# Two attentions and two expert layers on 8 cores: a reordered second attention and expert stage

## Chip, cores and metric

The kernel runs on one Trainium2 chip, on all 8 of its cores. Each core has its own 4 of the 32 sequences; all cores run the same program and exchange nothing. The metric is the device time in microseconds of the slowest core. The kernel before took 209.32 us (median of 3 runs, 209.30 to 210.14).

## What is computed

`x` is 32 x 128 x 128 and the context 32 x 77 x 96, in fp32. Four blocks follow one another, each with a residual; the first three act on a layer norm of x, and so does the fourth:

```python
x = x + xattn0(layernorm(x), ctx)   # 16 heads of 64, 77 keys, softmax, output projection Wo + bo
x = x + router_ffn(layernorm(x))    # 16 routed experts (top 4) and one shared
x = x + xattn1(layernorm(x), ctx)   # as xattn0, other weights
x = x + ffn1(layernorm(x))          # below
# ffn1, on h = layernorm(x): one-head attention, then 8 dense experts weighted by a softmax gate
h = h + softmax((h@Wq + bq) @ (h@Wk + bk).T / sqrt(128)) @ (h@Wv + bv) @ Wo + bo
y = sum_e softmax(h@Wg + bg)[e] * (relu(h @ W1[e] + b1[e]) @ W2[e] + b2[e])    # 128 -> 512 -> 128
ffn1 = h + y
```

## The kernel before

Five engine programs are written out by hand, each one in order, and semaphores tie them together: TensorE (PE), ScalarE (ACT), VectorE (DVE), GpSimd (POOL) and SyncE (SP, which issues all loads and stores). A value that needs fp32 accuracy is split into a high part (fp32r) and a low part (the rest), and a product is three matmuls (`split3`, lines 79 to 81): high by high, high by low, low by high. So each operand needs a rounding to the high part, mostly by ScalarE, and a subtraction for the low part, by VectorE or GpSimd.

**Second attention** (layer 1, from about 100 us of the span). Its 8 items are pairs of a batch and a half of the heads, worked through in slots k = 0 to 8. In slot k, TensorE transposes the softmax weights of item k-2 (`weights_T`, line 530), makes the scores of item k (lines 79 to 81 on `kp` and `xh`), runs what `x1_fill` adds, and multiplies the weights with the values (`attended`, line 550). Slots 5, 6 and the stretch behind slot 8 also hold the output projection (`projected`, line 580). VectorE sums the exponentials of item k-1 (line 1515), takes the reciprocal, then the maxima of item k (1502) and the differences (1509). ScalarE copies the transposed weights out (`weights_T`, 1149), rounds one piece of an expert weight (`w_hi`, 1115), copies the attended result (1154) and takes the exponentials of item k (1143). GpSimd scales by the reciprocal (`normed`, 1954) and subtracts one weight piece's low part (`w_lo`, 1947). The tokens of the batches come in two pairs: the first is normalised, transposed and split ahead of slot 0; of the second, `normalise(2, 1)` stands ahead of slot 0 on VectorE, the transposition `tokens_T(1, 1)` in slot 0 on TensorE, `tokens_hi(1, 1)` in slot 0 on ScalarE, `tokens_lo(1, 1)` (line 1487) in slot 1 on VectorE.

**Way out** (`f1_start`). The one-head attention of ffn1 for the first pair of batches is woven into the end of the second attention: transposition (`f1_tokens_T(0)`), queries and keys (`f1_qk`), values, scores, weights transposed (line 897) and attended. Six matmuls without a use (line 1017) stand ahead of the experts.

**Experts.** 32 steps s, four to a unit of work. `f1_up(s)` (two groups of three matmuls in the first 16 steps, 128x256 each; then one group of 128x512) makes the hidden values, ScalarE's `f1_relu` (1362) moves them out, `f1_hi` (1369, ScalarE) or a cast (1817, VectorE) rounds them, `f1_lo` (1819, VectorE) makes the low part, and `f1_down(s)` multiplies by the second weights, three steps behind `f1_up`. The first third has the second pair's attention woven in (`f1_tokens_T(1)` to `f1_gates_T(1)`). After each unit VectorE scales the unit's result by the gate (`f1_scale`, 1810) and GpSimd adds it to `acc` (2038). The last weight pieces, 12 to 15 of 16, get their low parts from GpSimd between the first additions (`w_lo(12 + 2 * u)`).

**End.** `f1_out` adds three terms in PSUM by matmuls with the identity (line 997): `acc` ahead of the last `f1_down`, the scaled result of the unit before the last, and that of the last (line 1884, in halves). VectorE adds this to x (1891) and SP stores each half.

The order of work is set by these lists alone; nothing is planned at run time. The excerpt below has the functions touched.

Of the kernel before, what the change touches and what calls it, by code (L numbers as in the profile page):

```python
# [23 lines left out]
P = 128  # L24
BANK = 512
NB = 32 // CORES
PAIR = 2
# [37 lines left out]
RESIDUAL_AT = (18, 22)  # L65

BANK1 = {"tokens": (7, 4), "qk": (1, 5), "v": (0, 6), "s": (2, 7), "wT": (3, 4), "o": (0, 5),
# [101 lines left out]
def network(nc, a, out):  # L169
    with ExitStack() as ctx:  # L170
# [237 lines left out]
        def _(pe):  # L408
# [145 lines left out]
            def projected(L, b, halves=(0, 1)):  # L554
# [12 lines left out]
                if b == 1:  # L567
                    pe.wait_ge(S["x_upd"], b)
                elif b % PAIR == 1:
                    pass  # L570
                elif L == 0:
                    pe.wait_ge(*((S["v_sb"], 8), (F["gate_sb"], 1))[b // PAIR])
                else:
                    pe.wait_ge(*((M["t_sb"], 3), (M["xT_sb"], 1))[b // PAIR])
# [242 lines left out]
            def x1_fill(k, ahead):  # L817
                if k == 0 and ahead:
                    tokens_T(1, 1)
                    keys_behind(7)  # L820
                    pe.wait_ge(X[1]["xnT_lo"], 1)
                    values(1, 6, values_bank(1, 6))
                if k == 2 and ahead:
                    pe.wait_ge(X[1]["xnT_lo"], NPAIR)
                    values(1, 7, values_bank(1, 7))
# [4 lines left out]
                if ahead:  # L830
                    if k == 8:
                        f1_tokens_T(0)
                    return
# [4 lines left out]
                if k == 3:  # L838

                    pe.wait_ge(LD["small1"], 16 * len(f1_small))  # L840
                    pe.wait_ge(X[1]["v_sb"], ITEMS)
# [10 lines left out]
            def f1_tokens_T(pr):  # L852
                pe.wait_ge(LN["xn"], NB * 3 + PAIR * (pr + 1))
                if pr == 0:
                    pe.wait_ge(X[1]["x_upd"], PAIR)
# [6 lines left out]
            def f1_qk(pr):  # L862
# [3 lines left out]
                if pr == 0:  # L866
# [3 lines left out]
                    pe.wait_ge(X[1]["sub"], ITEMS - 1)  # L870
# [4 lines left out]
                split3(T, bank(BANK1["qk"][pr], P, PW), qk_h[:, 0:P], qk_l[:, 0:P], xh[:, ts], xl[:, ts])  # L875
                split3(T, bank(BANK1["qk"][pr], P, PW, PW), qk_h[:, P:], qk_l[:, P:], xh[:, ts], xl[:, ts]).then_inc(M["qk_psum"], 1)

# [106 lines left out]
            def f1_out(n):  # L984


                if n == 0:
                    pe.wait_ge(M["acc"], E1 - 2 + LEAD)
                    pe.wait_ge(M["gb_sb"], E1)
                elif n == 1:  # L990
                    pe.wait_ge(M["scaled"], E1 - 1)
                src = (acc, part[:, (E1 - 2) % 2], part[:, (E1 - 1) % 2])[n]
                for pr in range(NPAIR):
                    if n == 2:
                        pe.wait_ge(M["scaled"], E1 + pr)
                    for _, b, bs in batches(pr):
                        last = T.matmul(bank(4 + b, P, P), src[:, bs], ident[:], start=n == 0, stop=n == 2)
                    if n == 2:
                        last.then_inc(M["yo_psum"], 1)

            def f1_start():
# [3 lines left out]
                projected(1, 2, (0,))  # L1005
# [13 lines left out]
            def f1():  # L1019
# [6 lines left out]
                f1_qk(1)  # L1026
                f1_v(1)
                f1_down(0)
# [13 lines left out]
                f1_up(7)  # L1042
                f1_logits(1)
                f1_spread(0)
                f1_down(5)
# [10 lines left out]
                for s in range(12, CI + LAG1):  # L1056
# [7 lines left out]
                    if s == CI + LAG1 - 2:  # L1064
                        f1_out(0)
                f1_out(1)
                f1_out(2)


# [38 lines left out]
        def _(act):  # L1108
# [47 lines left out]
            def slot(L, k, before_exp, after_exp):  # L1156
                if 2 <= k < ITEMS + 2:
                    weights_T(L, k - 2)
                before_exp(k)
                if 2 <= k < ITEMS + 2 and attended_on_act(L, k - 2):  # L1160
# [116 lines left out]
            def x1_before(k):  # L1277
                if k == 0:
                    tokens_hi(1, 1)

                    act.wait_ge(F["x_upd"], NPAIR)
                if k == 3:
                    values(1, 7, values_bank(1, 7))
# [12 lines left out]
            def x1_after(k):  # L1296
                if k == 0:
                    keys(1, 7, KEYS1_BANK[7])
                    values(1, 6, values_bank(1, 6))
                if k == 8:  # L1300
# [15 lines left out]
            def f1_queries(pr):  # L1316
# [3 lines left out]
                for i, dst in enumerate((qT1, kT1)):  # L1320
                    S_.activation(dst[:, pr * PW:(pr + 1) * PW], bank(BANK1["qk"][pr], P, PW, i * PW), ACT.Identity,
# [758 lines left out]
```

## Time and profile before

| | us |
|---|---|
| median of 3 runs (lowest, highest) | 209.32 (209.30, 210.14) |
| the profiled execution, whole | 209.44 |
| its span, slowest core (5) | 207.7 |
| spans of the 8 cores | 206.3 to 207.7 |

The span runs from the first to the last instruction of a core; 1.74 us of the profiled execution lie around it. A time in a row is counted from the start of the span. "Busy" is the time in which at least one instruction of an engine was in flight; matmuls overlap, and a busy TensorE can still lose time between groups. PEclk is the clock granted to TensorE as a share of full speed.

### The profile page before, as it was taken

The numbers are of one execution on the slowest core, as the hardware profiler recorded it, in microseconds if no ns is written. First come the engines' busy times: TensorE is split into PE (matmuls) and PEld (weight loads), VectorE is DVE, ScalarE is ACT, GpSimd is POOL, SyncE is SP. The second block draws the span as 40 slices with busy tenths as digits, with TensorE's granted clock in tenths as the row PEclk, the third lists the DMA queues.
The fourth block names the chain that finished last, engine by engine and source line by source line (L and its number), as shares of the span: only waits on it lengthen the run. The fifth ranks groups of instructions, "written<-read, shape, count | busy, mean of one in ns | idle before, by whom it ended". The sixth has DMA issues, their size and how long they took to land.

```text
span 207.7 us, 3932 instructions; the slowest of 8 cores (206.3 to 207.7 us)
## 1 busy us (share of the span) xinstructions
PE 193.8 (93%) x1396; PEld 159.8 (77%) x1396; DVE 157.1 (76%) x329; ACT 133.7 (64%) x261; POOL 78.9 (38%) x99
## 2 busy tenths in 40 slices
PE   6888989999999998999988999899987999999994
PEld 2578867789898885657866899699887999678884
DVE  0178978777875898895996856855597789999973
ACT  2266937655751699664658976763777799867840
POOL 0012545255241022670645886773200028933300
PEclk9999999999999999999999999999999999999999
DMA  5999590000041000000123230323100000000001
GB/s 73 221 245 175 203 226 0 5 0 5 0 143 62 0 3 0 0 2 0 43 85 116 101 103 6 101 75 94 36 0 2 3 0 0 3 2 0 0 0 51
DMA packets 15417, 11.33 MB, mean 55 GB/s; under 512 B 3573, under 2 KB 13359, under 8 KB 15399
## 3 DMA queue, kind: packets, MB, share of 16 engines
q1 hardware_dynamic: 15399, 11.10, 20.5%
q8 instruction: 11, 0.18, 0.4%
q14 instruction: 7, 0.06, 0.1%
HBM read 10.83 MB, written 0.26 MB: 53 GB/s over the span
## 4 chain that ended last, share of the span: by engine, by line
PE 60%; DVE 16%; ACT 13%; issue 4%; DMA 3%; POOL 1%; SPq 0%; ACTq 0%; DVEq 0%
PE banks L79 10%; PE banks L80 8%; PE banks L81 8%; PE banks L550 8%; PE banks L580 7%; PE banks L530 5%; ACT f_h L1362 3%; DMA raw<-in_L_xattn_Wq 3%; DVE f_hl L1819 2%; DVE kp_l L1563 2%; DVE x_prob L1509 2%; ACT x_pT L1149 2%; DVE x_mx L1502 2%; PE banks L474 2%; PE banks L641 1%
## 5 line engine op out<-in xcount | busy, mean ns | idle before, releaser
L1954 POOL TENSOR_TENSOR x_prob<-x_prob,x_ri 128x308 f32<-128x308 f32 x32 | 21.7, 699 | 25.6 <-DVE x_ri L1517 25.5
L1819 DVE TENSOR_TENSOR f_hl<-f_h,f_hh 128x512 fp32r<-128x512 f32 x32 | 28.2, 890 | 3.2 <-ACT f_hh L1369 2.6
L1362 ACT ACTIVATE f_h<-banks,f_cols 128x256 f32<-128x256 f32 (+1 forms) x48 | 24.5, 547 | 7.4 <-PE banks L81 7.0
L2038 POOL TENSOR_TENSOR f_acc<-f_acc,f_part 128x256 f32<-128x256 f32 (+1 forms) x10 | 10.9, 1092 | 31.9 <-ACT f_acc L1417 21.7
L79 PE MATMUL banks<-f_hh,f_w_h 128*128 128x256 f32 (+1 forms) x58 | 20.4, 351 | 1.6 <-DVE f_hl L1819 1.0
L1149 ACT COPY x_pT<-banks 77x512 f32<-77x512 f32 x32 | 17.0, 582 | 7.0 <-PE banks L530 6.8
L79 PE MATMUL banks<-xh,f_w_h 128*128 128x256 f32 (+1 forms) x58 | 20.2, 348 | 0.6 <-ACT f_h L1224 0.4
L1947 POOL TENSOR_TENSOR f_w_l<-raw,f_w_h 128x512 fp32r<-128x512 f32 x14 | 18.6, 1327 | 3.7 <-ACT f_w_h L1115 3.0
L80 PE MATMUL banks<-xl,f_w_h 128*128 128x256 f32 (+1 forms) x58 | 19.3, 333 | 0.0
L80 PE MATMUL banks<-f_hl,f_w_h 128*128 128x256 f32 (+1 forms) x58 | 19.3, 332 | 0.0
L81 PE MATMUL banks<-f_hh,f_w_l 128*128 128x256 f32 (+1 forms) x58 | 19.2, 331 | 0.0
L81 PE MATMUL banks<-xh,f_w_l 128*128 128x256 f32 (+1 forms) x58 | 19.2, 331 | 0.0
L550 PE MATMUL banks<-x_pT,v 77*64 77x128 f32 x256 | 17.5, 279 | 1.6 <-ACT x_pT L1149 1.6
L530 PE MATMUL banks<-ident,x_prob 128*77 128x128 f32 x128 | 17.4, 276 | 0.9 <-POOL x_prob L1954 0.7
L550 PEld LDWEIGHTS banks<-x_pT,v 77*64 77x64 f32 x256 | 13.6, 136 | 5.6 <-ACT x_pT L1149 3.4
L530 PEld LDWEIGHTS banks<-ident,x_prob 128*77 128x77 f32 x128 | 14.5, 147 | 3.2 <-POOL x_prob L1954 2.6
L580 PE MATMUL banks<-wo,x_oT 128*128 128x128 f32 x128 | 16.5, 280 | 0.0
L580 PEld LDWEIGHTS banks<-wo,x_oT 128*128 128x128 f32 x128 | 15.1, 192 | 1.0 <-issue 1.0
L1502 DVE TENSOR_REDUCE x_mx<-banks 128x8 f32<-128x616 f32 x16 | 12.6, 785 | 4.0 <-PE banks L81 3.9
L79 PEld LDWEIGHTS banks<-f_hh,f_w_h 128*128 128x128 f32 x58 | 10.9, 188 | 5.8 <-DVE f_hl L1819 2.7
L1515 DVE TENSOR_REDUCE x_rs<-x_prob 128x8 f32<-128x616 f32 x16 | 12.5, 784 | 3.6 <-ACT x_prob L1143 3.5
L1143 ACT ACTIVATE x_prob<-x_prob 128x616 f32<-128x616 f32 x16 | 11.5, 719 | 4.7 <-DVE x_prob L1509 4.6
(245 smaller groups left out, 499.7 us busy)
## 6 DMA issues: line engine op xcount, KB each, us to landing
raw<-in_L_ffn_W SPq DMA_DIRECT2D x8, 512.0 KB, 4.4
wo<-in_L_xattn_Wo SPq DMA_DIRECT2D x2, 512.0 KB, 7.7
raw<-in_L_xattn_Wv SPq DMA_DIRECT2D x2, 384.0 KB, 7.1
raw<-in_L_xattn_Wq SPq DMA_DIRECT2D x2, 256.0 KB, 7.0
f_h<-in_L_ffn_up_w SPq DMA_DIRECT2D x1, 512.0 KB, 9.3
f_h<-in_L_ffn_down_w SPq DMA_DIRECT2D x1, 512.0 KB, 5.5
raw<-in_L_xattn_Wq SPq DMA_DIRECT2D x1, 512.0 KB, 5.9
raw<-in_L_xattn_Wk SPq DMA_DIRECT2D x2, 192.0 KB, 6.0
```

Of the source, the lines that this page charges most:

```text
L79: pe.matmul(out, a_hi, b_hi, start=first, stop=False)
L80: pe.matmul(out, a_hi, b_lo, start=False, stop=False)
L81: return pe.matmul(out, a_lo, b_hi, start=False, stop=last)
L530: last = T.transpose(bank(4 + odd, NK, P, m * P), prob[:, j % 3, HALF * odd + m], ident[:])
L550: last = T.matmul(ps[DH * odd:DH * (odd + 1), at:at + P], v[:, b, h * DH:(h + 1) * DH], pT[:, j % 2, HALF * odd + m], start=True, stop=True)
L580: last = T.matmul(bank(WO_BANK[b], P, P), oT[:, c, b % PAIR], wo[L][:, c * P:(c + 1) * P], start=c == 0, stop=c == NCH - 1)
L1149: S_.copy(pT[:, j % 2, HALF * odd:HALF * (odd + 1)].rearrange("k m t -> k (m t)"), bank(4 + odd, NK, BANK)).then_inc(X[L]["t_sb"], 1)
L1362: last = S_.activation(h1[:, s % RING1, hs], bank(s % 2, P, hs.stop - hs.start, hs.start), ACT.Relu, bias=cols[:, c:c + 1])
L1502: x_steps[L].link(V.tensor_reduce(mx[:, j % 2].rearrange("p (o m) -> p o m", o=2), sim_ps(j), AX_X, ALU.max))
L1819: V.tensor_tensor(hl1[:, b], h1[:, b], hh1[:, b].bitcast(F32), ALU.subtract).then_inc(M["h_lo"], 1)
L1947: G.tensor_tensor(lo[0:rows, ws], raw[0:rows, s, piece * BANK:(piece + 1) * BANK], hi[0:rows, ws].bitcast(F32), ALU.subtract).then_inc(RAW ...
L1954: G.tensor_tensor(prob[:, j % 3, hs], prob[:, j % 3, hs], ri[:, j % 2, hs].unsqueeze(2).broadcast_to([P, HALF, NK]), ALU.mult).then_inc(X[ ...
```

## The change

On TensorE, `values(1, 7)` goes from slot 2 to slot 0, ahead of slot 1, and `tokens_T(1, 1)` the other way. `normalise(2, 1)` and `tokens_lo(1, 1)` go from ahead of slot 0 and from the middle of slot 1 to the ends of slots 1 and 2 on VectorE, `tokens_hi(1, 1)` to slot 2 on ScalarE (which copies `values(1, 7)` in slot 0 instead of slot 3), and GpSimd's `bias_added(1, 1)` to its turn 2. ScalarE copies the weights of item 0 in slot 1, ahead of that slot's exponentials. The first half of `projected(1, 2)` goes from behind `f1_scores(0)` into slot 8, ahead of the last but one `attended`. Queries and keys get a bank each, and VectorE adds the bias of the first keys. In the experts' first third the lists of TensorE, ScalarE and VectorE are reordered. The low parts of pieces 12 to 15 go to VectorE, after steps 13, 16, 20 and 24. At the end VectorE adds the two last units' results, and the identity matmuls of one of three terms go away.

```diff
+PIECES_AT = (13, 16, 20, 24)
-BANK1 = {"tokens": (7, 4), "qk": (1, 5), "v": (0, 6), "s": (2, 7), "wT": (3, 4), "o": (0, 5),
+BANK1 = {"tokens": (0, 4), "q": (1, 5), "k": (3, 5), "v": (0, 6), "s": (2, 7), "wT": (3, 4), "o": (0, 5),
 # TensorE, projected
-                    pe.wait_ge(*((M["t_sb"], 3), (M["xT_sb"], 1))[b // PAIR])
+                    pe.wait_ge(M["t_sb"], 3)
 # TensorE, x1_fill
                 if k == 0 and ahead:
-                    tokens_T(1, 1)
                     keys_behind(7)
...
                     values(1, 6, values_bank(1, 6))
+                    values(1, 7, values_bank(1, 7))
                 if k == 2 and ahead:
-                    pe.wait_ge(X[1]["xnT_lo"], NPAIR)
-                    values(1, 7, values_bank(1, 7))
+                    pe.wait_ge(X[1]["v_sb"], ITEMS)
+                    tokens_T(1, 1)
...
                         f1_tokens_T(0)
+                        projected(1, 2, (0,))
 # TensorE, f1_tokens_T(0) and f1_qk(0)
-                    pe.wait_ge(X[1]["x_upd"], PAIR)
+                    pe.wait_ge(X[1]["sub"], ITEMS - 1)
...
-                    pe.wait_ge(X[1]["sub"], ITEMS - 1)
+                    pe.wait_ge(X[1]["sub"], ITEMS)
 # TensorE, the end
-            def f1_out(n):
...
+            def f1_out_sum():
+                pe.wait_ge(M["acc"], E1 - 2 + LEAD)
+                pe.wait_ge(M["gb_sb"], E1)
+                for b in range(NB):
+                    T.matmul(bank(4 + b, P, P), acc[:, b * P:(b + 1) * P], ident[:], start=True, stop=False)
+            def f1_out(pr):
+                pe.wait_ge(M["scaled"], E1 + 1 + 2 * pr)
+                for _, b, bs in batches(pr):
+                    last = T.matmul(bank(4 + b, P, P), part[:, (E1 - 1) % 2, bs], ident[:], start=False, stop=True)
+                last.then_inc(M["yo_psum"], 1)
 # TensorE, f1_start and f1
                 f1_scores(0)
-                projected(1, 2, (0,))
                 attended(1, ITEMS - 1)
...
                 f1_qk(1)
+                f1_down(0)
                 f1_v(1)
-                f1_down(0)
...
                 f1_up(7)
+                f1_down(5)
                 f1_logits(1)
                 f1_spread(0)
-                f1_down(5)
...
-                    if s == CI + LAG1 - 2:
-                        f1_out(0)
-                f1_out(1)
-                f1_out(2)
+                f1_out_sum()
+                for pr in range(NPAIR):
+                    f1_out(pr)
 # ScalarE, slot
-                if 2 <= k < ITEMS + 2:
+                if 2 <= k < ITEMS + 2 and (L, k) != (1, 2):
                     weights_T(L, k - 2)
                 before_exp(k)
+                if (L, k) == (1, 1):
+                    weights_T(1, 0)
...
 # ScalarE, f1
                 f1_hi(4)
+                f1_weights_T(1)
+                f1_relu(5)
                 w_hi(10)
-                f1_relu(5)
-                f1_weights_T(1)
                 w_hi(11)
                 f1_hidden(1)
                 f1_relu(6)
+                f1_hidden_sb(1)
                 f1_hi(6)
-                f1_hidden_sb(1)
 # VectorE, x1_fill
+                if k == 1:
+                    normalise(2, 1)
+                if k == 2:
+                    tokens_lo(1, 1)
...
                 if k == 8:
+                    f1_keys()
                     f1_values(0)
 # VectorE, f1
                 f1_lo(0)
+                f1_lo(1)
                 f1_values(1)
+                f1_gates(0)
                 f1_bias2_rows()
-                f1_gates(0)
-                f1_lo(1)
                 f1_maxima(1)
...
                 f1_gates_lo(0)
-                w_lo(10)
                 f1_lo(4)
                 f1_hidden(1)
+                w_lo(10)
                 f1_lo(5)
...
                     f1_lo(s)
+                    if s in PIECES_AT:
+                        w_lo(12 + PIECES_AT.index(s))
...
                     V.tensor_tensor(part[:, (E1 - 1) % 2, ts], bank(2 + (E1 - 1) % 2, P, PW, pr * PW), gb[:, (E1 - 1) % 2, ts],
                                     ALU.mult).then_inc(M["scaled"], 1)
+                    dve.wait_ge(M["scaled"], E1 + 2 * pr)
+                    V.tensor_tensor(part[:, (E1 - 1) % 2, ts], part[:, (E1 - 1) % 2, ts], part[:, (E1 - 2) % 2, ts],
+                                    ALU.add).then_inc(M["scaled"], 1)
 # GpSimd
-                if u < 2:
-                    w_lo(12 + 2 * u)
-                    w_lo(13 + 2 * u)
```

## Rows read from the trace of the kernel before

**Rows 1.** Page, part 1: busy us (share of the span) and instructions of each engine.

```profile
PE 193.8 (93%) x1396; PEld 159.8 (77%) x1396; DVE 157.1 (76%) x329; ACT 133.7 (64%) x261; POOL 78.9 (38%) x99
```

**Rows 2.** Windows, three stretches: length, then busy (instructions) per engine, PEclk, DMA share, GB/s.

```profile
114.20:134.20 20.00, 19.03 (x187) 16.65 (x187) 14.40 (x29) 14.87 (x31) 15.17 (x20) 1.00 0.26 81
144.95:162.80 17.85, 15.42 (x121) 14.32 (x121) 13.90 (x38) 13.86 (x36) 1.60 (x2) 1.00 0.06 18
...
183.10:201.30 18.20, 18.18 (x78) 14.76 (x79) 16.92 (x26) 13.36 (x22) 4.88 (x4) 1.00 0.00 0
```

**Rows 3.** Timeline engine by engine, way in: start, us, engine, line, operation, [idle before <- releaser].

```profile
106.70 1.36 POOL L1954 TENSOR_TENSOR x_prob<-x_prob,x_ri 128x308 f32<-128x308 f32 x2 [3.44 <-DVE x_ri L1517]
107.20 0.41 DVE L1487 TENSOR_TENSOR xl<-banks,xh 128x256 fp32r<-128x256 f32 x1
107.45 1.32 PE L530 MATMUL banks<-ident,x_prob 128*77 128x128 f32 x8
109.19 0.72 ACT L1143 ACTIVATE x_prob<-x_prob 128x616 f32<-128x616 f32 x1 [2.08 <-DVE x_prob L1509]
109.81 1.05 ACT L1149 COPY x_pT<-banks 77x512 f32<-77x512 f32 x2
...
114.26 1.09 PE L550 MATMUL banks<-x_pT,v 77*64 77x128 f32 x16 [0.29 <-ACT x_pT L1149]
```

**Rows 4.** Timeline engine by engine, way out, 134 to 141 us.

```profile
134.18 1.09 PE L550 MATMUL banks<-x_pT,v 77*64 77x128 f32 x16 [0.76 <-ACT x_pT L1149]
137.10 1.06 ACT L1149 COPY x_pT<-banks 77x512 f32<-77x512 f32 x2
138.77 1.09 PE L550 MATMUL banks<-x_pT,v 77*64 77x128 f32 x16
140.01 0.42 DVE L1771 TENSOR_TENSOR f_att<-f_att,f_sinv 128x256 f32<-128x256 f32 x1
140.79 0.38 PE L897 MATMUL banks<-ident,f_att 128*128 128x128 f32 x2
```

**Rows 5.** Waits of TensorE, 144.9 to 168.4 us: who waited for whom, total, times, longest.

```profile
PE banks L904 <- ACT f_attT L1331: 0.7, 1, 0.7
PE banks L917 <- ACT xT L1341: 0.7, 1, 0.7
PE banks L79 <- DVE f_hl L1819: 0.7, 1, 0.7
PE banks L79 <- issue: 0.3, 1, 0.3
```

**Rows 6.** Timeline of VectorE at 150 us: `f1_values(1)` and the idle time before it.

```profile
150.03 0.42 DVE L1756 TENSOR_TENSOR f_v<-banks,f_vo 128x256 f32<-128x256 f32 x1 [1.08 <-PE banks L883]
```

**Rows 7.** Timeline engine by engine, experts: weight pieces, low parts, an addition, two matmul groups' starts.

```profile
156.51 0.69 DVE L1729 TENSOR_TENSOR f_w_l<-raw,f_w_h 128x512 fp32r<-128x512 f32 x1 [0.39 <-ACT f_w_h L1115]
...
168.66 0.69 DVE L1819 TENSOR_TENSOR f_hl<-f_h,f_hh 128x512 fp32r<-128x512 f32 x1 [0.23 <-ACT f_hh L1369]
...
171.69 1.30 POOL L1947 TENSOR_TENSOR f_w_l<-raw,f_w_h 128x512 fp32r<-128x512 f32 x1
171.79 1.76 DVE L1819 TENSOR_TENSOR f_hl<-f_h,f_hh 128x512 fp32r<-128x512 f32 x1 [0.65 <-ACT f_hh L1369]
...
178.21 0.39 PE L79 MATMUL banks<-xh,f_w_h 128*128 128x512 f32 x1
...
183.12 0.50 PE L79 MATMUL banks<-f_hh,f_w_h 128*128 128x512 f32 x1
...
190.98 1.67 POOL L2038 TENSOR_TENSOR f_acc<-f_acc,f_part 128x512 f32<-128x512 f32 x1 [3.23 <-DVE f_part L1810]
```

**Rows 8.** Timeline of VectorE, the end.

```profile
200.84 0.69 DVE L1819 TENSOR_TENSOR f_hl<-f_h,f_hh 128x512 fp32r<-128x512 f32 x1
...
203.10 0.76 DVE L1884 TENSOR_TENSOR f_part<-banks,f_gb 128x256 f32<-128x256 f32 x2 [0.98 <-PE banks L81]
204.44 0.87 DVE L1891 TENSOR_TENSOR x<-x,banks 128x256 f32<-128x256 f32 x2 [0.58 <-PE banks L997]
```

More of the change, by code:

```diff
@@ L840, in x1_fill @@
                     pe.wait_ge(LD["small1"], 16 * len(f1_small))
-                    pe.wait_ge(X[1]["v_sb"], ITEMS)
+                    pe.wait_ge(X[1]["xnT_lo"], NPAIR)
                     T.transpose(bank(7, P, CI + 2), rows1[:], ident[0:CI + 2, 0:CI + 2])
@@ L874, in f1_qk @@
                 ts = slice(pr * PW, (pr + 1) * PW)
-                split3(T, bank(BANK1["qk"][pr], P, PW), qk_h[:, 0:P], qk_l[:, 0:P], xh[:, ts], xl[:, ts])
-                split3(T, bank(BANK1["qk"][pr], P, PW, PW), qk_h[:, P:], qk_l[:, P:], xh[:, ts], xl[:, ts]).then_inc(M["qk_psum"], 1)
+                split3(T, bank(BANK1["q"][pr], P, PW), qk_h[:, 0:P], qk_l[:, 0:P], xh[:, ts], xl[:, ts])
+                split3(T, bank(BANK1["k"][pr], P, PW, PW), qk_h[:, P:], qk_l[:, P:], xh[:, ts], xl[:, ts]).then_inc(M["qk_psum"], 1)
             def f1_v(pr):
@@ L982, in f1_spread @@
                 last.then_inc(M["gb_psum"], 1)
-            def f1_out(n):
[L987 to L999, printed above, removed]
+            def f1_out_sum():
[8 more added lines that the diff above has]
+                last.then_inc(M["yo_psum"], 1)
             def f1_start():
@@ L1278, in x1_before @@
                 if k == 0:
+                    act.wait_ge(F["x_upd"], NPAIR)
+                if k == 2:
                     tokens_hi(1, 1)
-                    act.wait_ge(F["x_upd"], NPAIR)
                 if k == 3:
-                    values(1, 7, values_bank(1, 7))
                     act.wait_ge(LD["small1"], 16 * len(f1_small))
@@ L1299, in x1_after @@
                     values(1, 6, values_bank(1, 6))
+                    values(1, 7, values_bank(1, 7))
                 if k == 8:
@@ L1319, in f1_queries @@
                     act.wait_ge(M["t_sb"], 1)
-                for i, dst in enumerate((qT1, kT1)):
-                    S_.activation(dst[:, pr * PW:(pr + 1) * PW], bank(BANK1["qk"][pr], P, PW, i * PW), ACT.Identity,
-                                  bias=cols[:, CI + i:CI + i + 1]).then_inc(M["qk_sb"], 1)
+                S_.activation(qT1[:, pr * PW:(pr + 1) * PW], bank(BANK1["q"][pr], P, PW), ACT.Identity,
+                              bias=cols[:, CI:CI + 1]).then_inc(M["qk_sb"], 1)
+                if pr == 1:
+                    S_.activation(kT1[:, PW:], bank(BANK1["k"][1], P, PW, PW), ACT.Identity,
+                                  bias=cols[:, CI + 1:CI + 2]).then_inc(M["qk_sb"], 1)
             def f1_exps(pr):
@@ L1539, in slot @@
                     keys_lo(1, 7, KEYS1_BANK[7])
-                    tokens_lo(1, 1)
                 if k < ITEMS and (L, k) != (0, 1):
@@ L1757, in f1_values, with f1_keys @@
                                 vo1[:, P:].unsqueeze(1).broadcast_to([P, PAIR, P]), ALU.add).then_inc(M["v_sb"], 1)
+            def f1_keys():
+                dve.wait_ge(M["qk_psum"], 1)
+                dve.wait_ge(M["t_sb"], 1)
+                V.tensor_tensor(kT1[:, 0:PW], bank(BANK1["k"][0], P, PW, PW), cols[:, CI + 1:CI + 2].broadcast_to([P, PW]),
+                                ALU.add).then_inc(M["qk_sb"], 1)
             def f1_maxima(pr):
@@ L1829, in x1_fill @@
                     return
+                if k == 1:
+                    normalise(2, 1)
+                if k == 2:
+                    tokens_lo(1, 1)
                 if k == 6:
@@ L1881, in f1 @@
                 dve.wait_ge(M["gb_sb"], E1)
+                dve.wait_ge(M["acc"], E1 - 2 + LEAD)
                 for pr in range(NPAIR):
@@ L1914, in _ @@
             tokens_lo(1, 0)
-            normalise(2, 1)
             keys_lo(1, 5, KEYS1_BANK[5])
@@ L2002, in _ @@
                 rstds(2, pr)
-            for pr in range(NPAIR):
-                bias_added(1, pr)
+            bias_added(1, 0)
             for k in range(1, ITEMS + 1):
@@ L2011, in _ @@
                 w_lo(k - 1)
+                if k == 2:
+                    bias_added(1, 1)
                 if k == 6:
```

## Prediction

> **What bounds the kernel now.** I read the page's busy shares first: TensorE is busy for 193.8 of 207.7 us [rows 1]. So the end can only move by what TensorE still loses between groups, and the next question is where it loses that. The windows answer it by stage [rows 2]: from 183.10 to 201.30 it is busy for 18.18 of 18.20 us, and in the attention's slots from 114.20 for 19.03 of 20.00; in the experts' first third (144.95 to 162.80) it lacks 2.43 of 17.85. In all three the granted clock is 1.00, the level of 2.4 GHz. Then I read the waits of TensorE in that third [rows 5], and last the timeline of each engine at the places that the change touches, because an engine's own list says what stands ahead of a late instruction. The reader is to see that the kernel is bound by TensorE nearly everywhere, with a few waits of 0.3 to 0.8 us for an in-order engine that was busy with something else. A reordering is worth the waits that it closes, and no more.
>
> The profiled execution took 209.44 us, 1.74 more than its span and 0.12 above the median of 209.32. The sum is made against 209.44, and 0.12 is taken off at the end.
>
> **Way in.** Removed from ahead of VectorE's maxima of item 1 is one subtraction of 0.41 us [rows 3]; `normalise(2, 1)` left the queue ahead of slot 0, where the maxima wait for TensorE's scores anyway, so that is taken at nothing. The exponentials of item 1 started at 109.19 and had waited for VectorE [rows 3]. By the subtraction alone they would start 0.3 to 0.4 sooner. But ScalarE now has to copy the weights of item 0 ahead of them. GpSimd's scaling ends at 106.70 + 1.36 = 108.06, TensorE's eight transpositions at 107.45 + 1.32 = 108.77, and the second copy, half of 1.05, then ends near 109.3. So the exponentials start at 109.3, some 0.1 later than before. The copies themselves end 1.5 us sooner than 109.81 + 1.05 = 110.86, and `attended` of item 0 with them. That doesn't reach the end: the next exponentials hang on VectorE's sums of item 1 and its differences of item 2, which follow the exponentials of item 1, and at 114.26 TensorE waited for copies that stand behind those next exponentials [rows 3]. From there it has hardly a gap [rows 2]. Added waits: behind `tokens_T(1, 1)`, which now waits for the moved normalisation, stands `attended` of item 0, and that has over a microsecond to spare; `tokens_lo(1, 1)` fills VectorE's wait for exponentials; `bias_added(1, 1)` lands in GpSimd's list, which has 4.83 of 20.00 us free in the slots behind [rows 2]. `values(1, 7)` fills TensorE's wait in slot 0. Term: **+0.1**; bounds -0.4 (the subtraction's length, if the copies don't hold the exponentials) and +0.3 (half a copy more on the path).
>
> No load moves. The loads of pieces 12 to 15 wait for the low parts of pieces 6 to 9, which stay where they are, so no transfer starts later; SP's stores wait for x alone.
>
> **Way out.** The last but one `attended` waited 0.76 us for ScalarE's copies [rows 4]. The first half of `projected(1, 2)` goes into that wait and out of the way of the last `attended`, which started at 138.77 although its copies ended at 137.10 + 1.06 = 138.16. So it comes 0.6 sooner. The next wait is VectorE's: the weights of the one-head attention are ready at 140.01 + 0.42 = 140.43, and TensorE turned to them at 140.79 [rows 4]. They don't get ready sooner, as scores and maxima keep their places, so of 0.6 only about 0.3 is left, and it is passed through the second half of the projections to the experts' start. VectorE's share in the bias (`f1_keys`) frees ScalarE by one instruction, but the copies behind it then wait for TensorE's transpositions: nothing. Term: **-0.3**; bounds 0 (the half takes up to 0.3 longer than the wait that it fills) and -0.6.
>
> **Experts' first third.** TensorE's named waits sum to 2.4 us [rows 5]. One by one:
> - `f1_down(1)` waits 0.7 for its low part. VectorE had idled 1.08 ahead of `f1_values(1)` [rows 6]; the subtraction of step 1 (0.69 [rows 7]) and its shorter cast now stand there. The wait goes. What is late next is `f1_down(2)`: its low part stays behind the maxima, and of the 0.9 that TensorE comes sooner VectorE makes good only a part, since its 1.08 are filled but not emptied of work. I leave 0.4 there, an estimate of about half the wait removed.
> - `f1_attended(1)` waits 0.7 for ScalarE's copy, which stood behind a weight piece and a relu. Both now follow it: it goes.
> - `f1_logits(1)` waits 0.7 for a ScalarE copy behind a rounding; the copy moves ahead and `f1_down(5)` fills the rest: it goes. What is late next is `f1_down(4)`: the low part of piece 10 now follows `f1_hidden(1)` and a rounding that moved back too. I leave 0.4.
> - The 0.3 in front of `f1_qk(1)` stays, while `f1_down(0)` fills a short gap of about 0.2 ahead of `f1_v(1)`.
>
> So 2.4 + 0.2 becomes 0.3 + 0.4 + 0.4 = 1.1, and two groups fewer restart from a standstill. I allow 0.2 for each: a group's first matmul takes 0.50 after a wait against 0.39 within a run [rows 7], and the tail of the matmul before counts as busy. 2.6 - 1.1 + 0.4 = 1.9, and another 0.1 where `f1_bias2` met a short wait. Term: **-2.0**; bounds -1.0 (each new wait 0.7, as long as those removed, and no restart saved) and -2.8 (all go).
>
> **Four low parts by VectorE.** Alone, a low part of a step takes VectorE 0.69; beside GpSimd's piece of 1.30 it took 1.76 [rows 7], 1.07 more. VectorE's own piece takes 0.69 [rows 7]. So per piece VectorE loses 0.69 and gets 1.07 back, 1.5 us over four, and GpSimd's additions start earlier. What this is worth is read from TensorE: from the start at 178.21 to that at 183.12 lie five groups of three 128x512 matmuls and one gate matmul. At the pace of the packed stretch, 18.18 / 78 = 0.233 each [rows 2], these 16 take 3.73, and they took 4.91. The 1.2 over are VectorE's lateness. Two of the pieces go to where VectorE is busy for 16.92 of 18.20 [rows 2]: 1.38 more than fills the 1.28 left, but a low part is used three steps after its `f1_up`, so 0.1 is hidden. Term: **-1.2**; bounds 0 and -1.4.
>
> **End.** The last `f1_down` loses the identity matmuls ahead of it, but its low part is ready only at 200.84 + 0.69 = 201.53 [rows 8], so it comes some 0.5 sooner, and VectorE's first product moves from 203.10 to 202.57. Behind it, one after the other, now stand product, sum, product, sum: 0.46 + 0.34 + 0.46 + 0.41 (the product rows of rows 8 for the pairs, a sum taken like a product), until 204.24. TensorE's last four matmuls and the last sum follow (204.9, then 0.42): 205.3, as the 204.44 + 0.87 = 205.31 of before. Term: **0**; bounds -0.4 (a shorter pair) and +0.2.
>
> Sum: 0.1 - 0.3 - 2.0 - 1.2 + 0 = -3.4; 209.44 - 3.4 = 206.04, and less 0.12 **205.9 us**.
>
> **Rivals.** (1) The low parts gain nothing: VectorE stays the late one around 180 us. For it speak its 16.92 of 18.20; against it the 1.07 that a piece on GpSimd cost. 205.9 + 1.2 = 207.1. The Trainium skill, "Perfetto Trace Analysis", section "Optimizing Scalar/DVE Operations", says that moving work between VectorE and GpSimd might not help, as they share an SBUF read port. By that rule the time would be this rival's; the 1.76 beside 0.69 agrees that they get in each other's way.
>
> (2) The first third's waits only move: ScalarE and VectorE are busy 13.86 and 13.90 of 17.85 there [rows 2], and each of TensorE's waits comes back at the next group. 205.9 + 2.0 = 207.9.
>
> (3) Neither counts: the reordered lists meet the same chain, and only the way out is left, 209.3 + 0.1 - 0.3 = 209.1.
>
> (4) Slower: each of VectorE's pieces meets one of GpSimd's additions and waits it out, 0.69 + 1.67 [rows 7] = 2.36. Four are 9.4; relief of 4 x 1.07 = 4.3 and idle time of 1.3 leave 3.9 of stall in TensorE behind step 13, on top of the 207.1 of rival 1: 211.0. It makes the kernel slower than before from about 1.95 a piece (2.2 more stall than room). Against it: the additions are as many as before, and each holds up one instruction of VectorE, piece or not.
>
> **How the numbers follow.** Forecast 0.58, with 204.9 to 206.8 as its own range; rival 1 0.17, rival 2 0.15, rival 3 0.06, rival 4 0.04. 0.5% (1.05 us) is about what a measurement of this kernel can tell from no change; the line is at 208.3. The forecast and rivals 1 and 2 lie below it: faster 0.90. Rival 3 is the same, 0.06; rival 4 slower, 0.04. The range goes from 204.6 (the terms' lower bounds together give -5.6, but they are unlikely to meet, so about 1.3 below the forecast) to 207.6, over rival 1 and into rival 2; rivals 3 and 4 and half of rival 2 are left out, 0.18.
>
> **What would show it.** Right: in the waits of TensorE between `f1_up(0)` and `f1_up(8)` none for `attT` or the `xT` copy ahead of the logits, and new ones of under half a microsecond at `f1_down(2)` and `f1_down(4)`; `f1_up(8)` some 2.3 us earlier; VectorE's low parts behind step 11 at 0.7 unless an addition runs; GpSimd's weight pieces gone behind 170 us; no gap of TensorE between step 15 and step 20; the exponentials of item 1 near 109.3. Wrong: a granted clock below 1.00 anywhere, gaps of TensorE behind a low part in the packed stretch, `f1_up(0)` not before 144.9, or the last `f1_down` not followed by the four instructions of VectorE as timed.

## The result and the profile after

The changed kernel took 206.38 us (median of 4 runs, 205.76 to 207.6) where the kernel before, run beside it, took 209.37: a ratio of 0.9852, with an interval from 0.982 to 0.9885. Run again later it took 206.17 (6 runs) beside 209.78: 0.9847, from 0.9822 to 0.9873. The profiled execution took 205.76 us with a span of 203.9.

The page, first the busy shares, then the group of VectorE's low parts of the steps (32 instructions; busy us, mean ns; idle time before them), and last the same group on the page of the kernel before:

```profile
PE 192.9 (95%) x1388; PEld 159.8 (78%) x1388; DVE 157.0 (77%) x336; ACT 133.4 (65%) x260; POOL 74.1 (36%) x95
...
L1826 DVE TENSOR_TENSOR f_hl<-f_h,f_hh 128x512 fp32r<-128x512 f32 x32 | 22.8, 721 | 2.1 <-ACT f_hh L1370 1.3
...
L1819 DVE TENSOR_TENSOR f_hl<-f_h,f_hh 128x512 fp32r<-128x512 f32 x32 | 28.2, 890 | 3.2 <-ACT f_hh L1369 2.6
```

Set beside [rows 1], TensorE does nearly the same work in a shorter span. VectorE has seven instructions more and is busy as long as before: the four pieces are new there, and the low parts of the steps, which took 28.2 us in the kernel before, take 22.8.

The windows from `f1_up(0)` to `f1_up(8)` and of the packed stretch (length, busy time of PE, PEld, DVE, ACT, POOL, granted clock, DMA share, GB/s), and the waits of TensorE from 140 us to the end:

```profile
144.41:160.31 15.90, 14.96 (x122) 14.32 (x121) 13.26 (x35) 13.22 (x34) 1.61 (x2) 1.00 0.04 13
180.00:198.00 18.00, 17.90 (x78) 14.21 (x77) 16.95 (x26) 12.95 (x22) 5.53 (x4) 1.00 0.00 0
```

```profile
PE banks L80 <- DVE f_w_l L1729: 0.4, 1, 0.4
PE banks L80 <- DVE f_hl L1826: 0.3, 1, 0.3
PE banks L80 <- issue: 0.3, 1, 0.3
```

The window that was 17.85 long and lacked 2.43 [rows 2] is 15.90 long and lacks 0.94. Of the three waits of 0.7 [rows 5] none is left; the two named waits that are left for VectorE are new. The timeline of TensorE says where:

```profile
152.96 0.39 PE L80 MATMUL banks<-f_hh,f_w_h 128*128 128x256 f32 x1 [0.28 <-DVE f_hl L1826]
...
157.41 0.36 PE L80 MATMUL banks<-f_hh,f_w_h 128*128 128x256 f32 x1 [0.41 <-DVE f_w_l L1729]
```

These are `f1_down(2)` and `f1_down(4)`, the two places at which the prediction left 0.4 each.

**A measure by stage.** The times of whole runs spread by one to two us, and differences of a few tenths drown in that. The traces show where the spread lies: VectorE's first sum of x ahead of the second attention starts between 95.8 and 100.0 us, by core and by execution, ahead of all that the change touches. Counted from the start of that sum, the marks of one kernel agree on all 8 cores within 0.13 us. So each kernel below is also read by these stretches, as medians over its 8 cores, in us: **in** to the exponentials of item 1; **slots** from there to `f1_up(0)` (it holds the way out); **third** to the bias matmuls (`f1_bias2`, gates times the second biases); **unit 3** from these to the spread for the fifth unit (`f1_spread`, the matmuls that spread a unit's gates over all rows); **units 4 to 6** to the spread for the eighth; **end** to VectorE's last instruction.

| kernel | in | slots | third | unit 3 | units 4 to 6 | end | all |
|---|---|---|---|---|---|---|---|
| before | 11.52 | 35.73 | 22.86 | 14.79 | 15.75 | 7.01 | 107.66 |
| changed | 11.62 | 35.53 | 20.88 | 13.91 | 15.36 | 7.14 | 104.42 |
| changed, pieces back | 11.62 | 35.53 | 20.87 | 14.78 | 15.75 | 7.14 | 105.69 |
| changed, third back | 11.62 | 35.54 | 22.85 | 13.91 | 15.36 | 7.13 | 106.40 |
| before, pieces only | 11.51 | 35.75 | 22.85 | 13.91 | 15.35 | 6.97 | 106.34 |
| before, third only | 11.51 | 35.75 | 20.88 | 14.78 | 15.75 | 7.01 | 105.69 |
| changed, end back | 11.61 | 35.53 | 20.86 | 13.91 | 15.36 | 6.96 | 104.24 |
| changed, way out back | 11.62 | 35.71 | 20.87 | 13.92 | 15.35 | 7.14 | 104.62 |

The change takes 3.24 us off: third -1.98, pieces -0.88 and -0.39, slots -0.20, in +0.10, end +0.13 (each rounded). "Back" means that this part of the change is undone. The kernels with the end or the way out back ran once each, as did those of three experiments below (exponentials first, third tuned, end in another order); they are read by the stretches alone. One of the ten executions with the pieces alone, at 222.89 us and with a granted clock of 0.86 on two cores, was in a slower state, and the ratio given for that kernel leaves it out.

### The profile page after: what moved, and what is told of

It reads as the page before. It is cut to its first block, busy times and chain, and to the rows that moved or that the text cites. A ratio compares the mean times of both kernels' runs of the same rounds, so it can differ in the third digit from the quotient of the medians.

```text
span 203.9 us, 3919 instructions; the slowest of 8 cores (203.0 to 203.9 us)
## 1 busy us (share of the span) xinstructions
PE 192.9 (95%) x1388; PEld 159.8 (78%) x1388; DVE 157.0 (77%) x336; ACT 133.4 (65%) x260; POOL 74.1 (36%) x95
## 4 chain that ended last, share of the span: by engine, by line
PE 72%; DVE 14%; ACT 7%; issue 2%; POOL 2%; ACTq 0%; DVEq 0%
PE banks L80 14%; PE banks L81 11%; PE banks L82 11%; PE banks L581 7%; PE banks L551 7%; PE banks L531 6%; PE banks L416 3%; DVE kp_l L1563 2%; PE banks L475 2%; DVE x_prob L1510 2%; PE banks L642 1%; DVE x_mx L1503 1%; PE banks L450 1%; ACT x_pT L1146 1%; PE banks L462 1%
## 5 line engine op out<-in xcount | busy, mean ns | idle before, releaser
L2056 POOL TENSOR_TENSOR f_acc<-f_acc,f_part 128x256 f32<-128x256 f32 (+1 forms) x10 | 11.7, 1174 | 35.1 <-ACT f_acc L1418 19.8
L1826 DVE TENSOR_TENSOR f_hl<-f_h,f_hh 128x512 fp32r<-128x512 f32 x32 | 22.8, 721 | 2.1 <-ACT f_hh L1370 1.3
L1131 ACT CAST kp_h<-banks 128x616 fp32r<-128x616 f32 x16 | 10.8, 677 | 5.0 <-PE banks L82 4.8
```

Source lines behind the costliest of these rows:

```text
L1826: V.tensor_tensor(hl1[:, b], h1[:, b], hh1[:, b].bitcast(F32), ALU.subtract).then_inc(M["h_lo"], 1)
```

## The experiments

### The four low parts, undone and alone

Theory: they are worth 1.2 us and nothing else hangs on them. Rival: they gain nothing (rival 1), or only together with the reordered third.

```diff
-PIECES_AT = (13, 16, 20, 24)
+PIECES_AT = ()
 # GpSimd, behind the additions of units 0 and 1
+                if u < 2:
+                    w_lo(12 + 2 * u)
+                    w_lo(13 + 2 * u)
```

> The changed kernel with the low parts of pieces 12 to 15 given back to GpSimd, all else as changed. My theory: beside a piece on GpSimd a step's low part takes VectorE 1.1 to 1.8 us instead of 0.69, TensorE gets late between steps 15 and 20 and loses 1.2 us there: about 1.2 us slower than the changed kernel (206.4 to 207.6), with a gap of TensorE at a low part (line 1826's tile) and the distance from the first matmul of f1_down(8) to that of f1_down(17) back from 13.6 to 14.8 us. Rival (the pieces gain nothing): within 0.3 us of the changed kernel and that distance at 13.6.

The same lines the other way round, put into the kernel before:

> The kernel before with only the four low parts moved from GpSimd to VectorE. My theory: f1_down(8) to f1_down(17) shrinks from 14.8 to 13.6 us, and the whole from 209.4 to 208.2, whether the first third is reordered or not. Rival: no change, as VectorE takes on 4 x 0.69 of work; or a gain only together with the reordered third.

Undone, the whole stretch gets 1.27 longer; alone, it gets 1.32 shorter, in the same two stretches and nowhere else. By device time the kernel without them stands at 0.9915 of before (0.9884 to 0.9946), that with them alone at 0.9962 (0.9935 to 0.9989), which is 0.8 us where the stretch shows 1.32. Rival 1 falls, and the parts add up. The timelines say why. In the kernel with the pieces back on GpSimd, GpSimd, VectorE and TensorE:

```profile
176.07 1.48 POOL L1964 TENSOR_TENSOR f_w_l<-raw,f_w_h 128x512 fp32r<-128x512 f32 x1
177.84 1.43 POOL L1964 TENSOR_TENSOR f_w_l<-raw,f_w_h 128x512 fp32r<-128x512 f32 x1 [0.28 <-ACT f_w_h L1112]
...
176.44 1.67 DVE L1826 TENSOR_TENSOR f_hl<-f_h,f_hh 128x512 fp32r<-128x512 f32 x1
178.03 0.68 DVE L1817 TENSOR_TENSOR f_part<-banks,f_gb 128x512 f32<-128x512 f32 x1
178.63 1.19 DVE L1826 TENSOR_TENSOR f_hl<-f_h,f_hh 128x512 fp32r<-128x512 f32 x1
...
180.73 1.12 DVE L1826 TENSOR_TENSOR f_hl<-f_h,f_hh 128x512 fp32r<-128x512 f32 x1
...
178.16 0.39 PE L80 MATMUL banks<-f_hh,f_w_h 128*128 128x256 f32 x1 [0.31 <-DVE f_hl L1826]
...
179.88 0.50 PE L80 MATMUL banks<-f_hh,f_w_h 128*128 128x512 f32 x1
...
181.90 0.50 PE L80 MATMUL banks<-f_hh,f_w_h 128*128 128x512 f32 x1
```

Each low part that meets a piece ends some 0.55 us after it: 176.44 + 1.67 = 178.11 behind 177.55, and 178.63 + 1.19 = 179.82 behind 179.27. The product of 178.03, whose first operand comes from a bank, lies wholly beside the second piece and takes its usual 0.68. The Trainium skill, "SBUF — State Buffer", section "Who interferes with whom", says that a VectorE instruction with two SBUF inputs contends with a GpSimd instruction that reads SBUF, and its section "Summary: rules for kernel authors" that the second one to issue is blocked until the first finishes. The first five rows agree, the unharmed product with its one SBUF input included.

The rest of the rows show what this costs TensorE. `f1_down` waits for its step's low part, and three of its groups start 0.05 us behind the end of one: at 178.16 behind 178.11, at 179.88 behind 179.82, and at 181.90 behind 180.73 + 1.12 = 181.85. Only the first wait is long enough for the trace to name it. Matmul by matmul beside the changed kernel, TensorE falls back by 0.58, 0.29 and 0.40 us at these three groups. That is the whole 1.27; up to the last `f1_down` no other group shifts by more than 0.05.

In the changed kernel, VectorE's four pieces, and GpSimd's additions that the last three of them meet:

```profile
171.99 0.68 DVE L1729 TENSOR_TENSOR f_w_l<-raw,f_w_h 128x512 fp32r<-128x512 f32 x1
...
175.59 1.23 DVE L1729 TENSOR_TENSOR f_w_l<-raw,f_w_h 128x512 fp32r<-128x512 f32 x1
...
181.55 1.23 DVE L1729 TENSOR_TENSOR f_w_l<-raw,f_w_h 128x512 fp32r<-128x512 f32 x1
...
187.51 1.78 DVE L1729 TENSOR_TENSOR f_w_l<-raw,f_w_h 128x512 fp32r<-128x512 f32 x1
...
175.02 2.40 POOL L2056 TENSOR_TENSOR f_acc<-f_acc,f_part 128x256 f32<-128x256 f32 x2 [3.50 <-DVE f_part L1817]
181.11 2.26 POOL L2056 TENSOR_TENSOR f_acc<-f_acc,f_part 128x256 f32<-128x256 f32 x2 [3.69 <-DVE f_part L1817]
187.07 1.67 POOL L2056 TENSOR_TENSOR f_acc<-f_acc,f_part 128x512 f32<-128x512 f32 x1 [3.69 <-DVE f_part L1817]
```

Three of four pieces do meet an addition, as rival 4 had it, and the four take 4.92 us in place of 2.76. But 187.51 + 1.78 = 189.29 is 0.55 behind the addition's end at 188.74: a piece pays what is left of the addition, not all of it. And VectorE gets back 28.2 - 22.8 = 5.4 us of its low parts (the kernel with the pieces back has 28.2 again, that with the pieces alone 22.8). Its busy time doesn't change; what changes is where it is late. With the pieces on GpSimd the lateness heaps up where they run (the one of 171.79 in [rows 7] and the two above); on VectorE two of them stand at 181 and 187, where the three steps between `f1_up` and `f1_down` cover them.

### The first third, undone and alone

Theory: its reordering is worth 2.0 us. Rival 2: its waits only move on.

```diff
 # TensorE
-                f1_down(0)
                 f1_v(1)
+                f1_down(0)
...
-                f1_down(5)
                 f1_logits(1)
                 f1_spread(0)
+                f1_down(5)
 # ScalarE
-                f1_weights_T(1)
-                f1_relu(5)
                 w_hi(10)
+                f1_relu(5)
+                f1_weights_T(1)
...
-                f1_hidden_sb(1)
                 f1_hi(6)
+                f1_hidden_sb(1)
 # VectorE
                 f1_lo(0)
-                f1_lo(1)
                 f1_values(1)
-                f1_gates(0)
                 f1_bias2_rows()
+                f1_gates(0)
+                f1_lo(1)
...
+                w_lo(10)
                 f1_lo(4)
                 f1_hidden(1)
-                w_lo(10)
```

> The changed kernel with the three lists of the experts' first third as before, all else as changed. My theory: TensorE's waits of 0.7 for attT, for the xT copy ahead of the logits and for the low part at f1_down(1) come back, and f1_up(0) to f1_up(8) takes 17.9 us instead of 15.9: about 2.0 us slower than the changed kernel (206.4 to 208.4). Rival (those waits only move, and something else made the stage shorter): less than 0.7 us slower.

The same lines the other way round, put into the kernel before:

> The kernel before with only the lists of the experts' first third reordered. My theory: f1_up(0) to f1_up(8) takes 15.9 us instead of 17.9 and the whole goes from 209.4 to 207.4, with the gap of 1.2 us around 180 us still there. Rival: the time won in the third is given back by f1_down(17), because GpSimd's pieces and VectorE's lateness stay where the weight loads put them: under 1 us gained in all.

Undone, the third takes 22.85 again; alone, 20.88. Nothing is given back behind it. By device time the first stands at 0.9953 of before (0.9925 to 0.9982), the second at 0.9941 (0.9914 to 0.9968). That second gain, 0.6%, is less than the stretch's 1.97 us (0.9%); the stretch is the finer measure, as the starts ahead of it scatter.

### Way in: the copies ahead of the exponentials

Theory: the exponentials of item 1 start later than before because ScalarE's copies of item 0 stand ahead of them. Rival: they hang on VectorE.

```diff
-                if (L, k) == (1, 1):
-                    weights_T(1, 0)
...
                     exps(L, k)
+                if (L, k) == (1, 1):
+                    weights_T(1, 0)
```

> The changed kernel with ScalarE's copies of item 0's weights put behind the exponentials of item 1, still in slot 1. All times from the start of VectorE's first sum into x ahead of the second attention. My theory: these copies hold the exponentials of item 1 back by 0.4 us (start at 11.62 in the changed kernel, 11.52 before), and the slots behind follow VectorE's chain: the exponentials start near 11.2, the attended of item 1 near 16.3 instead of 16.65, and the experts start (47.15) up to 0.35 sooner. Rival: something later binds (TensorE's own work in slots 3 to 7), and the experts' start moves by less than 0.1.

In the changed kernel, ScalarE's timeline:

```profile
107.77 1.24 ACT L1146 COPY x_pT<-banks 77x512 f32<-77x512 f32 x2 [0.55 <-PE banks L531]
108.91 0.71 ACT L1140 ACTIVATE x_prob<-x_prob 128x616 f32<-128x616 f32 x1
```

In this experiment:

```profile
109.18 0.72 ACT L1140 ACTIVATE x_prob<-x_prob 128x616 f32<-128x616 f32 x1 [1.25 <-DVE x_prob L1510]
109.80 1.05 ACT L1146 COPY x_pT<-banks 77x512 f32<-77x512 f32 x2
```

The first pair shows exponentials with no idle time ahead of them, right behind the copies; in the second ScalarE has been idle for 1.25, and they wait for VectorE's differences. Counted from the first sum, they come at 11.18 in place of 11.62, and `f1_up(0)` at 46.76 in place of 47.15: nearly all of it goes through to the experts, so the way in is a path, and it lost 0.1 where 0.3 was to be had.

### The two new waits of the third

Theory: low parts that are late by an instruction or two cause them, and four swaps close them. Rival: what comes sooner waits again behind them.

```diff
 # TensorE
-                f1_hidden_T(1)
                 f1_down(4)
+                f1_hidden_T(1)
 # ScalarE
-                f1_relu(5)
                 w_hi(10)
+                f1_relu(5)
 # VectorE
-                f1_bias2_rows()
-                f1_maxima(1)
                 f1_lo(2)
+                f1_maxima(1)
+                f1_bias2_rows()
...
-                f1_hidden(1)
                 w_lo(10)
+                f1_hidden(1)
```

> The changed kernel with the two new waits of the first third taken on: piece 10 is rounded ahead of relu 5 and its low part made ahead of f1_hidden(1), TensorE runs f1_down(4) ahead of f1_hidden_T(1), and VectorE makes the low part of step 2 ahead of the maxima, the bias rows behind them. My theory: the waits of 0.4 and 0.3 us of the changed kernel, at f1_down(4) and f1_down(2), close, and f1_up(0) to the bias matmuls takes 20.2 to 20.5 us instead of 20.88. Rival: the later f1_hidden_T(1) makes the logits late instead, and nothing is won (20.8 or more).

The first spread, ahead of `f1_up(8)`, comes 0.36 sooner (62.36 in place of 62.72), but the bias matmuls come at 68.02 as before, and VectorE's last instruction only 0.15 sooner. The waits of TensorE from 140 us on, and the timeline of TensorE at the bias and of VectorE:

```profile
PE banks L967 <- issue: 0.3, 1, 0.3
PE banks L80 <- issue: 0.3, 1, 0.3
PE banks L80 <- DVE f_hl L1826: 0.2, 1, 0.2
```

```profile
165.95 0.28 PE L82 MATMUL banks<-xh,f_w_l 128*128 128x256 f32 x1
166.57 0.47 PE L967 MATMUL banks<-f_gT,f_b_h 72*128 72x512 f32 x1 [0.34 <-issue]
...
165.33 0.69 DVE L1826 TENSOR_TENSOR f_hl<-f_h,f_hh 128x512 fp32r<-128x512 f32 x1
166.05 0.42 DVE L1810 TENSOR_TENSOR f_gT<-banks,f_gT 8x256 fp32r<-8x256 f32 x1
```

The bias matmul of 166.57 follows the end of VectorE's `f1_gates_lo(1)` at 166.47, which stood behind a step's low part. So here rival 2's way did happen, on a small scale: the wait moved to the next group that needs VectorE, and the 0.36 was gone there. The 0.14 that comes back behind the bias was not followed further. Both of the old waits are gone; the 0.2 that is left for a low part is new and stands one step later, at `f1_down(3)`.

### The end and the way out, undone

```diff
 # end back: TensorE, with the old f1_out
...
+                    if s == CI + LAG1 - 2:
+                        f1_out(0)
...
-                f1_out_sum()
-                for pr in range(NPAIR):
-                    f1_out(pr)
+                f1_out(1)
+                f1_out(2)
 # VectorE
-                    dve.wait_ge(M["scaled"], E1 + 2 * pr)
-                    V.tensor_tensor(part[:, (E1 - 1) % 2, ts], part[:, (E1 - 1) % 2, ts], part[:, (E1 - 2) % 2, ts],
-                                    ALU.add).then_inc(M["scaled"], 1)
```

> The changed kernel with the end as before: three terms summed by TensorE, none by VectorE. My theory: the two ends are worth the same; from the last gate matmul of TensorE to VectorE's last sum 7.14 us in the changed kernel becomes 6.97 to 7.05 (7.01 before, 6.97 with the pieces alone moved). Rival (the new end saves matmuls and so time): 7.3 or more.

```diff
 # way out back: TensorE, slot 8, then f1_start
-                        projected(1, 2, (0,))
...
                 f1_scores(0)
+                projected(1, 2, (0,))
                 attended(1, ITEMS - 1)
```

> The changed kernel with the first half of the third projection put back behind f1_scores(0). My theory: the last attended comes about 0.5 us later again, and the experts start 0.15 to 0.3 us later than the 47.15 us (from VectorE's first sum into x) of the changed kernel. Rival: the way out is bound by VectorE's softmax alone, and the start moves by less than 0.05.

The old end is 0.18 shorter (6.96 against 7.14), so the new one costs that. The old way out is 0.18 longer (35.71 against 35.53 in the slots). Only the place of the projection's first half is undone here; the banks and VectorE's `f1_keys` stay as changed.

### The end in another order, and all together

```diff
 # VectorE: both products, then both sums
                 for pr in range(NPAIR):
...
                                     ALU.mult).then_inc(M["scaled"], 1)
-                    dve.wait_ge(M["scaled"], E1 + 2 * pr)
+                for pr in range(NPAIR):
+                    ts = slice(pr * PW, (pr + 1) * PW)
+                    dve.wait_ge(M["scaled"], E1 + pr)
 # TensorE
-                pe.wait_ge(M["scaled"], E1 + 1 + 2 * pr)
+                pe.wait_ge(M["scaled"], E1 + 2 + pr)
```

> The changed kernel with VectorE's four last instructions ahead of the output reordered: both products, then both sums, instead of product, sum, product, sum. In the changed kernel the stretch from the last spread to the last sum of VectorE takes 7.14 us, and 6.96 with the old end. Theory: the new end is longer because each sum waits out the end of the product right ahead of it on the same engine, and that price is paid twice in a row; with the other product between them the stretch takes 6.85 to 7.0. Rival: four instructions in a row on VectorE are the price whatever their order, because the old end left two of them to TensorE: 7.1 to 7.2. Nothing changes ahead of the last spread (97.28 us from the start of the second attention's first sum).

VectorE's last instructions in the changed kernel, then in this one:

```profile
198.79 0.42 DVE L1899 TENSOR_TENSOR f_part<-banks,f_gb 128x256 f32<-128x256 f32 x1 [0.46 <-PE banks L82]
199.25 0.42 DVE L1902 TENSOR_TENSOR f_part<-f_part 128x256 f32<-128x256 f32 x1
199.59 0.41 DVE L1899 TENSOR_TENSOR f_part<-banks,f_gb 128x256 f32<-128x256 f32 x1
200.04 0.42 DVE L1902 TENSOR_TENSOR f_part<-f_part 128x256 f32<-128x256 f32 x1
200.47 0.42 DVE L1909 TENSOR_TENSOR x<-x,banks 128x256 f32<-128x256 f32 x1
201.27 0.42 DVE L1909 TENSOR_TENSOR x<-x,banks 128x256 f32<-128x256 f32 x1 [0.37 <-PE banks L997]
```

```profile
198.85 0.76 DVE L1899 TENSOR_TENSOR f_part<-banks,f_gb 128x256 f32<-128x256 f32 x2 [0.45 <-PE banks L82]
199.52 0.75 DVE L1904 TENSOR_TENSOR f_part<-f_part 128x256 f32<-128x256 f32 x2
200.74 0.87 DVE L1911 TENSOR_TENSOR x<-x,banks 128x256 f32<-128x256 f32 x2 [0.47 <-PE banks L997]
```

An instruction that needs the one right ahead of it (it waits for its semaphore) starts 0.46 after that (198.79 to 199.25), one that doesn't 0.34 (199.25 to 199.59). In pairs, the four take 1.42 in place of 1.67, and the end takes 6.99, about the 6.96 of the old end. So all but 0.03 of the price was the order.

Together with the exponentials first and the four swaps, and with the bias matmuls moved too:

```diff
-                f1_bias2()
                 f1_down(8)
+                f1_bias2()
```

> The changed kernel with four further moves together: the exponentials of item 1 ahead of ScalarE's copies of item 0 (alone it gave 0.39), the four swaps in the first third that close the waits for low parts (alone 0.15), the bias matmuls behind f1_down(8) instead of ahead of it, and both products ahead of both sums at the end. From the start of the second attention's first sum to the last instruction of VectorE the changed kernel takes 104.42 us. Theory: the tuned third gave its 0.36 back at the bias matmuls alone, so with these moved it is kept, and the sum is 104.42 - 0.39 - 0.36 - 0.2 (end) = 103.5, 0.9 less than the changed kernel in time, a ratio to before of about 0.981. Rival: the wait moves on to the next group behind the bias (f1_down(9) or the spread of unit 2), and the third keeps 0.15: 103.7; if the end gains nothing either, 103.9.

> The changed kernel once more, beside the run above on the same chip. Theory: 104.4 from the start of the second attention's first sum to the last instruction of VectorE, within 0.05, and a ratio to before of 0.982 to 0.989, as it was measured; what varies from execution to execution lies ahead of that first sum. Rival: the stretch itself varies by some tenths, and the parts weighed at 0.1 to 0.2 in the other runs are not to be told from it.

The combined kernel takes 103.58 from the first sum, 0.84 less than the changed kernel, which gave 104.42 again. The in and end stretches are those of the single experiments (11.18 and 7.00). From `f1_up(0)` to the spread for the fifth unit it takes 34.46, against 34.78 in the changed kernel and 34.63 with the swaps alone: the 0.36 of the swaps is kept but for 0.04. By device time it took 205.6 us (5 runs, 205.38 to 205.77), 0.9811 of before (0.9786 to 0.9836); the changed kernel beside it 206.17 (205.94 to 207.1). No run of the one reaches into the runs of the other, though the two intervals overlap. It is the fastest of all kernels here. Its waits of TensorE from 138 us on show no bias any more:

```profile
PE banks L997 <- DVE f_part L1904: 0.3, 1, 0.3
PE banks L551 <- ACT x_pT L1146: 0.3, 1, 0.3
PE banks L80 <- issue: 0.3, 1, 0.3
PE banks L983 <- ACT f_acc L1418: 0.2, 1, 0.2
PE banks L80 <- DVE f_hl L1826: 0.2, 1, 0.2
```

The new 0.2 for `f_acc`, the spread of unit 2 behind ScalarE's copy of the bias result, is the rival's wait at the next group, but smaller than what was won.

## Why the prediction was right, and where not

Its sum was -3.4 us; the stretch shows -3.24. Of the half microsecond between 205.9 and 206.38, 0.16 is this; the rest lies outside the stretch, where the executions scatter. Term by term:

- **Way in** (+0.1): +0.10. The exponentials stand behind the copies, as argued from GpSimd's scaling and TensorE's transpositions. The lower bound of -0.4, "if the copies don't hold the exponentials", is nearly what putting them behind gave: 11.18 against 11.52, -0.34.
- **Way out** (-0.3): -0.20 in the slots (-0.18 when undone alone). Mis-sized. The wait of 0.76 [rows 4] was filled, but by 0.98 us of projection (132.93 to 133.91), and the last `attended` and the weights' transposition now wait, the first for ScalarE's copies, the second for weights that VectorE has ready at 139.73 + 0.42 = 140.15:

```profile
132.93 1.06 PE L581 MATMUL banks<-wo,x_oT 128*128 128x128 f32 x8
133.91 1.09 PE L551 MATMUL banks<-x_pT,v 77*64 77x128 f32 x16
...
137.94 1.09 PE L551 MATMUL banks<-x_pT,v 77*64 77x128 f32 x16 [0.27 <-ACT x_pT L1146]
...
139.73 0.42 DVE L1778 TENSOR_TENSOR f_att<-f_att,f_sinv 128x256 f32<-128x256 f32 x1
...
140.21 0.44 PE L899 MATMUL banks<-ident,f_att 128*128 128x128 f32 x2
```

  The second of these the prediction saw; that the half is longer than the wait was only in its bound. So the last `attended` comes 0.48 sooner than with the half put back (40.67 against 41.15, counted from the first sum), not 0.6; the weights come 0.06 later, and 0.18 is left at `f1_up(0)`.
- **First third** (-2.0): -1.98. All three named waits went; of the new ones it put at 0.4, 0.4 and 0.3, the trace has 0.28, 0.41 and 0.3. The windows bear out the allowance for groups that restart from a standstill as well: idle time fell by 1.49 (2.43 to 0.94, with 1.5 forecast) and busy time, on the same matmuls, by 0.46 (15.42 to 14.96, with 0.4 allowed); which matmuls got shorter stays open. The short wait at `f1_bias2` hardly counts: 0.03 of the 1.98 lies behind the window, where 0.1 was set. The sign "`f1_up(8)` some 2.3 us earlier" does not follow from the terms, which give 2.1 up to there; it came 2.09 earlier, counted from the first sum.
- **Low parts** (-1.2): -1.27. The mechanism held: TensorE lost its time to late low parts, at the three groups shown above. But VectorE's balance, which stood beside it, had two steps wrong: a piece on VectorE was taken at 0.69 and took 1.23 on the mean, since it meets additions; and the relief was larger than 4.3 us, as the low parts alone got 5.4 back. The gain of 1.5 for VectorE was 5.4 - 4.92 = 0.5. The term came out because it was read from TensorE's rows and not from this balance.
- **End** (0): +0.13, or 0.18 when undone alone, within its bound of +0.2. The four instructions came as timed (0.46, 0.34, 0.45, 0.42); from the end of the second sum to VectorE's last instruction the trace has 201.27 - 200.46 = 0.81, where 204.9 - 204.24 = 0.66 had been set.

Rival 1 and the rule named with it ("Perfetto Trace Analysis" of the Trainium skill, "Optimizing Scalar/DVE Operations": moving work between VectorE and GpSimd might not help) did not come true here, as the 1.27 shows. Rivals 2 and 3 fell with the experiments on the third. Rival 4 had the right mechanism with the wrong price, 2.36 where it is 0.68 to 1.78, and TensorE has no wait for a low part behind step 11.

## What to carry to other kernels

A piece of work belongs on the engine where it delays others least, and its price is not its own duration: here four subtractions moved to the busier engine left that engine's busy time unchanged and freed 1.27 us, because the low parts that TensorE waits for were no longer held up. When a reordering closes a wait, look at once for the next group that needs the same engine (here the bias matmuls) and give it a filler in the same edit. On one in-order engine, put independent instructions between dependent ones.

## What was not expected of the hardware

- A low part or a weight piece of VectorE beside GpSimd's piece or addition ends about 0.55 us after it (178.11 and 177.55, 179.82 and 179.27, 189.29 and 188.74), while a product with one operand in PSUM isn't delayed (0.68).
- With a GpSimd instruction beside them, some of VectorE's casts from SBUF to SBUF take 0.96 instead of 0.41 (in the changed kernel at 176.74, beside the addition that ends at 177.42).
- A dependent instruction of VectorE on 128x256 starts 0.46 after its predecessor's start, an independent one 0.34 (198.79, 199.25 and 199.59 in the changed kernel).
- The start of the second attention varies by some 4 us between cores and executions (95.8 to 100.0), and what follows it, counted from there, by at most 0.13 between the cores of an execution.
